# Fetching the low part of the first-layer expert weights from DRAM instead of subtracting it in each tile

**Profiler page.** One profiled execution on the slowest core, in us unless ns is written; L12 is line 12 of the kernel. 1 busy time (PEld: TensorE's weight loads), 2 busy tenths in 40 slices (PEclk: granted clock), 3 DMA queues, 4 the chain that ended last, 5 costly groups with the idle time before them and its releaser, 6 DMA issues. The chain is left out here.

```text
span 736.1 us, 16008 instructions
## 1 busy us (share of the span) xinstructions
PE 621.8 (84%) x4415; PEld 587.0 (80%) x4416; DVE 550.7 (75%) x1190; ACT 358.8 (49%) x791; POOL 429.6 (58%) x437
## 2 busy tenths in 40 slices
PE   4999999976999984688887999899889889899980
PEld 4999999973778763678787988799889889888870
DVE  6786655532687777398887888998899899899960
ACT  0132000001665564456665677667767676666740
POOL 3256500000057777888886677677677767676763
PEclk9999999999999985689999999999999999999995
DMA  8721000008237744545544344344434444343432
GB/s 287 172 77 54 1 0 0 0 0 243 79 120 234 231 152 137 196 124 123 131 81 75 60 84 83 61 80 66 83 60 84 73 71 79 64 81 63 86 37 35
DMA packets 58791, 69.27 MB, mean 94 GB/s; under 512 B 13074, under 2 KB 45019, under 8 KB 58636
## 3 DMA queue, kind: packets, MB, share of 16 engines
q0 software_dynamic: 21344, 27.65, 21.4%
q1 hardware_dynamic: 37420, 41.31, 19.2%
HBM read 32.05 MB, written 36.87 MB: 94 GB/s over the span
## 5 line engine op out<-in xcount | busy, mean ns | idle before, releaser
L508 POOL DMA_INDIRECT out_dram<-arena,y_row x112 | 186.0, 1661 | 35.7 <-issue 34.6
L488 POOL DMA_INDIRECT routed<-arena,dest x98 | 98.5, 1005 | 149.9 <-DVE dest L796 121.6
L1116 PE MATMUL bank<-xth,w1cur 128*128 128x256 f32 x448 | 135.7, 303 | 59.0 <-DVE xtl L908 46.3
L616 ACT ACTIVATE hbuf<-bank,b1cur 128x256 f32<-128x256 f32 x224 | 99.5, 471 | 137.5 <-PE bank L1118 137.5
L1007 PE MATMUL bank<-arena 125*98 125x64 bf16 x800 | 147.1, 363 | 4.6 <-DVE arena L696 4.6
L1007 PEld LDWEIGHTS bank<-arena 125*98 125x98 bf16 x800 | 146.8, 281 | 4.7 <-DVE arena L696 4.7
L1116 PEld LDWEIGHTS bank<-xth,w1cur 128*128 128x128 f32 x448 | 89.4, 199 | 69.8 <-issue 68.0
L1132 PE MATMUL bank<-w2h,hth 128*128 x448 | 130.7, 292 | 2.0 <-DVE htl L919 2.0
L1117 PE MATMUL bank<-xtl,w1cur 128*128 128x256 f32 x448 | 130.5, 291 | 0.0
L1118 PE MATMUL bank<-xth,w1cur 128*128 128x256 f32 x448 | 130.3, 291 | 0.0
L1133 PE MATMUL bank<-w2l,hth 128*128 x448 | 126.3, 282 | 0.0
(11 more groups left out here) (174 smaller groups left out, 1002.8 us busy)
## 6 DMA issues: line engine op xcount, KB each, us to landing
xg<-routed SPq DMA_DIRECT2D x56, 259.0 KB, 3.1
arena<-in_x_dram SPq DMA_DIRECT2D x6, 896.0 KB, 7.4
w1r<-in_L_ffn_W_dram SPq DMA_DIRECT2D x2, 2048.0 KB, 12.9
hbuf<-in_L_ffn_W_dram SPq DMA_DIRECT2D x8, 512.0 KB, 6.4
out_dram<-arena SPq DMA_DIRECT2D x7, 512.0 KB, 3.2
routed<-pad_rows SPq DMA_DIRECT2D x9, 259.0 KB, 4.0
out_dram<-arena SPq DMA_DIRECT2D x6, 384.0 KB, 2.6
out_dram<-arena,y_row POOLq DMA_INDIRECT x112, 4.0
```

The costliest lines, as they stand in the source:

```text
L488: pool.indirect_dma_start(out=routed[:, :], out_offset=bass.IndirectOffsetOnAxis(dest[0:rows, g % RINGS, k, j:j + 1], 0), in_=ring[g % RIN ...
L508: pool.indirect_dma_start(out=out[:, :], out_offset=bass.IndirectOffsetOnAxis(y_row[:, q, h:h + 1], 0), in_=ybuf[:, q % 2, h, :], in_offse ...
L616: act.activation(hbuf[:, b, m, :], bank[2 + 2 * b + m // 2][:, (m % 2) * TILE:(m % 2 + 1) * TILE], ACT.Gelu, bias=b1cur[:, b, m:m + 1]).th ...
L1116: pe.matmul(o, w1cur[:, b, 0, cols], xth[:, b, k, :], start=(k == 0), stop=False)
```

**Old kernel.**

| what | value |
|---|---|
| time, median of 3 (lowest, highest) | 738.77 us (738.15, 742.01) |
| profiled execution: span of its instructions | 736.1 us (its own device time is not listed apart from the three) |
| TensorE (PE) busy | 84% |
| VectorE (DVE) busy | 75% |
| GpSimd (POOL) busy | 58% |
| ScalarE (ACT) busy | 49% |
| PE busy, 500 to 600 us | 88.78 us |
| mean granted TensorE clock, 500 to 600 us | 1.00 |
| DMA engines, mean busy share, 500 to 600 us | 0.44 |

**Task.**

```python
x = x + gnn(layernorm(x), dst, node_vec)          # degree histogram, 256->256->256
xn = layernorm(x) * gamma + beta
top_vals, top_idx = top_k(xn @ Wr + br, 2)
w = softmax(top_vals)
for e in range(8):                                 # D = 256, H = 512
    h   = gelu(xn @ W1[e] + b1[e])                 # first layer
    y_e = h @ W2[e] + b2[e]                        # second layer
    y   = y + y_e * w_full[..., e, None]
out = x + y
```

**Patch.** Early in the kernel, where the second-layer weights are split, the low part of all eight first-layer weight blocks is now made too (ScalarE copies the high part, GpSimd subtracts all 1024 columns) and SyncE stores it to a DRAM tensor of eight blocks, 128 x 1024 float32 each. In the expert phase both subtractions are gone. ScalarE issues a DMA that fetches the low block of the slot two ahead (512 KB), and still copies the high part. `layer1` waits for the fetch and for the copy. A new semaphore covers the small bias copy.

```diff
+        w1_low_parts = nc.dram_tensor("w1_low_parts", (E * P, EW), F32).ap()
 # sync, early loop over experts (and two more after it)
+                    sp.wait_ge(S["w1_low"], 2 * i + b - 1)
+                    sp.dma_start(w1_low_parts[bass.ds((2 * i + b - 2) * P, P), :],
+                                 w1cur[:, b, 1, :].bitcast(F32)).then_inc(w1_stored[b], 16)
 # gpsimd, early loop over experts
+                    pool.wait_ge(S["w1_high"], e + 1)
+                    pool.tensor_tensor(w1cur[:, b, 1, :], w1r[:, bass.ds(e * EW, EW)], w1cur[:, b, 0, :].bitcast(F32), ALU.subtract).then_inc(S["w1_low"], 1)
 # gpsimd, expert phase
-            def low_weights(s, b, n):
-                pool.wait_ge(S["wcur_high"], s + 1)
-                carry_waits(n)
-                e = pool.value_load(slot_ei[0:1, bass.ds(s, 1)], min_val=0, max_val=E - 1)
-                pool.tensor_tensor(w1cur[:, b, 1, H:EW], w1r[:, bass.ds(e * EW + H, H)], w1cur[:, b, 0, H:EW].bitcast(F32),
-                                   ALU.subtract).then_inc(S["wcur_low1"], 1)
-            low_weights(0, 0, 1)
-            low_weights(1, 1, 2)
-            scatter(GROUPS - 2, 0, 4)
-            low_weights(2, 0, 3)
-            low_weights(3, 1, 4)
-            scatter(GROUPS - 2, 4, GROUP)
+            scatter(GROUPS - 2)
...
             for s in range(8):
-                send_y(s, s % 4, 2 * s + 5)
-                low_weights(s + 4, s % 2, 2 * s + 6)
+                send_y(s, s % 4, s + 1)
                 if s < GROUP:
                     scatter(GROUPS - 1, s, s + 1)
 # scalar, early
+                act.copy(w1cur[:, b, 0, :], w1r[:, bass.ds((2 * i + b) * EW, EW)]).then_inc(S["w1_high"], 1)
 # scalar, expert phase
+            def load_weights(s, b, e):
                 if later(s, 2):
                     act.wait_ge(S["h_ps"], KH * (s - 1))
+                act.dma_start(w1cur[:, b, 1, :].bitcast(F32), w1_low_parts[bass.ds(e * P, P), :]).then_inc(w1cur_in[b], 16)
...
                 gelu(s, b, 3)
+                if to_come > 2:
+                    e = act.value_load(slot_ei[0:1, bass.ds(s + 2, 1)], min_val=0, max_val=E - 1)
+                    load_weights(s + 2, b, e)
 # vector, expert phase
-                dve.tensor_copy(b1cur[:, b, :], b1t[:, bass.ds(e * KH, KH)])
-                dve.wait_ge(S["wcur_high"], s + 1)
-                dve.tensor_tensor(w1cur[:, b, 1, 0:H], w1r[:, bass.ds(e * EW, H)], w1cur[:, b, 0, 0:H].bitcast(F32),
-                                  ALU.subtract).then_inc(S["wcur_low0"], 1)
+                dve.tensor_copy(b1cur[:, b, :], b1t[:, bass.ds(e * KH, KH)]).then_inc(S["b1_ready"], 1)
 # tensor
-                pe.wait_ge(S["wcur_low0"], s + 1)
-                pe.wait_ge(S["wcur_low1"], s + 1)
+                pe.wait_ge(S["wcur_high"], s + 1)
+                pe.wait_ge(w1cur_in[b], next_in - 16 * b)
```

More of the change, by code:

```diff
@@ L37 @@
     beta_bc_ready w1_in b1_in b2_in mix_ps mix_copied mix_split mix_placed wrg_ready
-    w2_high w2_low onehot onehot_used degree sqrt_in sqrt_out feats_ready feat_kept
+    w1_high w1_low w2_high w2_low onehot onehot_used degree sqrt_in sqrt_out feats_ready feat_kept
     pool_step dve_step
     hid_ps hid_ready gnn_ps x1_ready stats_ready var_ready std_ready norm_ready
-    u_ready ut_ps ut_ready logit_ps logits_read mask_ready pos_ps dest_ready fill_ready early_table late_table
-    pads_sent wcur_high wcur_low0 wcur_low1
+    u_ready ut_ps ut_ready logit_ps logits_read mask_ready pos_ps dest_ready fill_ready early_table late_table wcur_high
+    pads_sent
     xt_ps xn_ready xth_ready xt_ready lead_step lead_ready tanh_ready weight_ready h_ps h_ready hth_first hth_second htl_ready
-    y_ps yb_ready y_ready y_sent carried
+    b1_ready y_ps yb_ready y_ready y_sent carried
 """.split()
@@ L247, in gnn_ffn_kernel @@
         xg_in = [sem(f"s_xg_in{r}") for r in range(2)]
+        w1cur_in = [sem(f"s_w1cur_in{r}") for r in range(2)]
+        w1_stored = [sem(f"s_w1_stored{r}") for r in range(2)]
         block = ctx.enter_context(nc.Block())
@@ L331, in _ @@
                                  w2_dram[bass.ds(2 * i + b, 1)].rearrange("a p k d -> p (a k) d")).then_inc(stage_w2[b], 16)
+                    sp.wait_ge(S["w1_low"], 2 * i + b - 1)
+                    sp.dma_start(w1_low_parts[bass.ds((2 * i + b - 2) * P, P), :],
+                                 w1cur[:, b, 1, :].bitcast(F32)).then_inc(w1_stored[b], 16)
+            for b in range(2):
+                sp.wait_ge(S["w1_low"], E - 1 + b)
+                sp.dma_start(w1_low_parts[(E - 2 + b) * P:(E - 1 + b) * P, :],
+                             w1cur[:, b, 1, :].bitcast(F32)).then_inc(w1_stored[b], 16)
             sp.wait_ge(S["mix_split"], 1)
@@ L510, in send_y @@
                                             compute_op=ALU.add).then_inc(S["y_sent"], 16)
-            def low_weights(s, b, n):
-                pool.wait_ge(S["wcur_high"], s + 1)
-                carry_waits(n)
-                e = pool.value_load(slot_ei[0:1, bass.ds(s, 1)], min_val=0, max_val=E - 1)
-                pool.tensor_tensor(w1cur[:, b, 1, H:EW], w1r[:, bass.ds(e * EW + H, H)], w1cur[:, b, 0, H:EW].bitcast(F32),
-                                   ALU.subtract).then_inc(S["wcur_low1"], 1)
-            pool.wait_ge(S["w1_in"], 16 * KD)
-            pool.wait_ge(S["early_table"], 1)
-            low_weights(0, 0, 1)
-            low_weights(1, 1, 2)
-            scatter(GROUPS - 2, 0, 4)
-            low_weights(2, 0, 3)
-            low_weights(3, 1, 4)
-            scatter(GROUPS - 2, 4, GROUP)
+            scatter(GROUPS - 2)
             for t in LAST_STORES:
@@ L539, in _, with high_parts @@
                 for q in range(4):
-                    send_y(4 * i + q, q, 8 * i + 2 * q + 5)
-                    low_weights(4 * i + q + 4, q % 2, 8 * i + 2 * q + 6)
+                    send_y(4 * i + q, q, 4 * i + q + 1)
             for q in range(4):
-                send_y(SLOT_TILES - 4 + q, q, 2 * SLOT_TILES - 3 + q)
+                send_y(SLOT_TILES - 4 + q, q, SLOT_TILES - 3 + q)
         @block.scalar
         def _(act):
-            with act.Fori(0, E // 2) as i:
+            def high_parts(i, b):
+                act.wait_ge(stage_w2[b], 16 * i + 16)
+                act.copy(w2h[:, bass.ds((2 * i + b) * EW, EW)], stage[b]).then_inc(S["w2_high"], 1)
+                act.wait_ge(S["w1_in"], 16 * KD)
+                if later(i, 1):
+                    act.wait_ge(w1_stored[b], 16 * i)
+                act.copy(w1cur[:, b, 0, :], w1r[:, bass.ds((2 * i + b) * EW, EW)]).then_inc(S["w1_high"], 1)
+            for b in range(2):
+                high_parts(0, b)
+            with act.Fori(1, E // 2) as i:
                 for b in range(2):
-                    act.wait_ge(stage_w2[b], 16 * i + 16)
-                    act.copy(w2h[:, bass.ds((2 * i + b) * EW, EW)], stage[b]).then_inc(S["w2_high"], 1)
+                    high_parts(i, b)
             act.wait_ge(S["small_in"], 32)
@@ L605, in tanh, with high_weights @@
                 act.activation(half_tanh[:, b, :], lead[:, b, 1, :], ACT.Tanh, scale=0.5).then_inc(S["tanh_ready"], 1)
-            def high_weights(s, b, e):
+            def load_weights(s, b, e):
                 if later(s, 2):
                     act.wait_ge(S["h_ps"], KH * (s - 1))
+                act.dma_start(w1cur[:, b, 1, :].bitcast(F32), w1_low_parts[bass.ds(e * P, P), :]).then_inc(w1cur_in[b], 16)
+            def high_weights(b, e):
                 act.copy(w1cur[:, b, 0, :], w1r[:, bass.ds(e * EW, EW)]).then_inc(S["wcur_high"], 1)
@@ L613, in gelu @@
                 act.wait_ge(S["h_ps"], KH * s + m // 2 * 2 + 2)
+                if m == 0:
+                    act.wait_ge(S["b1_ready"], s + 1)
                 if later(s, 2):
@@ L646, in expert_step @@
                 if to_come > 2:
-                    e = act.value_load(slot_ei[0:1, bass.ds(s + 2, 1)], min_val=0, max_val=E - 1)
-                    high_weights(s + 2, b, e)
+                    high_weights(b, e)
             act.wait_ge(S["early_table"], 1)
-            act.wait_ge(S["w1_in"], 16 * KD)
+            for b in range(2):
+                act.wait_ge(w1_stored[b], 16 * E // 2)
             for s in range(2):
                 e = act.value_load(slot_ei[0:1, s:s + 1], min_val=0, max_val=E - 1)
-                high_weights(s, s, e)
+                load_weights(s, s, e)
+                high_weights(s, e)
             for s in range(2):
@@ L891, in leads, with first_bias @@
                 dve.scalar_tensor_tensor(lead[:, b, 1, :], lead[:, b, 0, :], 2.0, gap, ALU.mult, ALU.subtract).then_inc(S["lead_ready"], 1)
-            def low_weights(s, b, e):
+            def first_bias(s, b, e):
                 if later(s, 2):
                     dve.wait_ge(S["h_ready"], KH * (s - 1))
-                dve.tensor_copy(b1cur[:, b, :], b1t[:, bass.ds(e * KH, KH)])
-                dve.wait_ge(S["wcur_high"], s + 1)
```

(18 more changed lines are left out.)

**Estimate beforehand.** It took GpSimd to limit the first eight expert slots and GpSimd's send loop to hold the later 48. Sum: 738.8 - 20 - 12 = about 707 us, range 690 to 728 us.

**Outcome.** The kernel now needs 0.98% more time.

| | before | after |
|---|---|---|
| time, median of 4 (lowest, highest) | 739.63 us (738.15, 742.01) | 747.52 us (745.98, 748.06) |
| ratio after / before, 95% interval | | 1.0098 [1.0076, 1.0121] |
| profiled execution: time, span | span 736.1 us | 748.06 us, span 746.3 us |
| VectorE busy, GpSimd busy | 75%, 58% | 59%, 48% |
| HBM read over the span | 32.05 MB | 61.41 MB |

The account below looks back on a forecast made before the run.

Parts of the forecast that it names:

- step 1: Early splitting and storing, under the degree count where GpSimd has time to spare: claimed to cost 0.
- step 2: Expert phase's start and first eight slots: removing GpSimd's subtractions and fences wins 16 us plus about 6, taken as 20.
- step 3: Later 48 slots: send loop 6.6 us against about 7.2, landings lengthened by fetches; wins 0.25 us each, 12 us.
- The forecast's own way to end slower: Expert phase: fetches lengthen landings from 4.0 to 5.4 us, send loop takes 8.0; 757 us; chance of slower 0.09.

**Why the prediction was wrong.**

It said 707 us, 690 to 728; the kernel took 747.5 us, 1.0% more than before. The main cause of the outcome is the early splitting: GpSimd's eight added subtractions hold up VectorE, TensorE waits 8 us longer for it (12.6 us for 4.6), and the stages behind the degree count start 9 to 10 us late. The gain forecast for the expert phase was almost all taken back, by the next gate and by the new traffic. Against the forecast about 10 us were lost in step 1 below, 18 in step 2 and 13 in step 3.

1. **That the early splitting and storing costs nothing, since GpSimd has time to spare under the degree count. This step failed, and it is enough to turn the sign.** GpSimd did have time to spare there, but its subtraction holds up VectorE: one-hot instructions of 0.7 to 1.0 us took 2.8 to 3.2 us while one ran. Twelve subtractions stood in a row from 40 to 75 us, and in them VectorE made a pair of one-hots in 5.9 us where TensorE used one up in 3.2. Put alone into the kernel before, the early part gave 1.0146 [1.0129, 1.0163]. With only the eight subtractions taken out of the kernel after, copies and stores kept, it took 737.7 us, 0.998 of before. The trace of before had the effect twice. In the early stage itself, a compare of 0.69 us took 2.90 us beside the second-layer subtractions, and TensorE did not wait, since these came in twos with pauses between. In the later slots, a VectorE subtraction of 0.69 us took 2.2 us beside GpSimd's. The Trainium skill, page "SBUF — State Buffer", section "Who interferes with whom", has it that a VectorE instruction with two SBUF inputs contends with a GpSimd instruction that reads SBUF, and that the contention is an exclusive lock. The trace agrees: the one-hot compares have two SBUF inputs, and each ends 0.55 or 0.83 us after a subtraction's end, a little less than it takes alone (0.68 or 0.97 us).

2. **That about 20 us are won at the start and in the first eight slots. This step failed: 1.5 us were won in those slots, and nothing ahead of them.** TensorE's wait of 10 us for the first low part did go. It came back at slot 2, 10.60 us for that slot's rows, since the loads of slot 2 and of the second-layer bias stand behind the fifth scatter group, which moved with the late start (from 299.27 to 308.82 us) and not with the removed subtractions. GpSimd, freed, waited 7.80 us for slot 0's result. With slots 2 and 3 loaded ahead of that gate the first send came 7.3 us sooner and the kernel took 736.7 us. In the eight slots the subtraction's 2 us became a wait: sends landed in 5.6 us for 4.4, so a slot took 8.3 us for 8.5. With the fetch cut to 1/16 of its bytes those eight slots took 59.2 us in place of 66.1.

3. **That 0.25 us a slot, 12 us, are won later. This step failed: the 47 later slots took 1.1 us more.** The mechanism was named rightly: the loop of the sends sets the slot, 0.66 us for fence and start, 1.87 us to the second issue, then the landing of the second send. This last term was mis-sized. The forecast's 0.25 us left about 4.4 us for it; from the second issue to the next fence the kernel after took 4.62 us on average, so that the loop came to 7.16 us, where the whole slot had stood at 7.14. With 64 of the 1024 columns fetched it took 4.08, and the slot 6.62, just the 6.6 that the prediction had worked out for the loop. Relieving VectorE and GpSimd is thus worth 0.5 us a slot, and the fetch takes 0.5 us.

4. **The forecast's own way to end slower**, that the landing grows to 5.4 us and the kernel takes 757 us, was the right direction by the wrong amount. Its sum kept the 20 us of step 2 and had no early cost, so that it lay within 10 us of the result only because its errors offset one another.

Of the 25.6 us that the small fetch won in the 47 later slots, the median slot (6.55 us for 6.99) makes up about 21. The rest lies in a few long slots of the kernel after. Matmuls of layers 1 and 2 took 0.28 us as a rule and 0.41 us, spaced 0.21 us for 0.12, in stretches in which the granted clock was at the lower level. Between 400 and 700 us 62 of 1,984 were of the long kind in the kernel after, 15 of 1,994 before, none with 64 or 512 columns or plain sends. That is about 6 us of TensorE's time (62 x 0.094), but no fence in the later slots was ended by TensorE's or ScalarE's work, nearly all by a landing, so it is not shown that they cost the kernel 6 us. What the trace shows is a way round: after such a stretch ScalarE issues the next fetch late, behind the second send and no longer ahead of it, and this send lands 2 us later. Timeline of the kernel after, GpSimd and ScalarE's queue, such a slot (6.26 us from the second issue to the next fence) and the one behind it (4.63 us):

```profile
472.56 2.04 POOL L520 DMA_INDIRECT out_dram<-arena,y_row  x1 [0.31 <-issue]
474.31 0.35 ACTq L613 DMA_DIRECT2D w1cur<-w_low_parts  x1
478.82 0.19 POOL L510 TENSOR_TENSOR fence<-fence 128x1 f32<-128x1 f32 x1 [4.22 <-DMA out_dram<-arena,y_row]
...
480.44 0.34 ACTq L613 DMA_DIRECT2D w1cur<-w_low_parts  x1
481.34 1.99 POOL L520 DMA_INDIRECT out_dram<-arena,y_row  x1 [0.30 <-issue]
485.97 0.19 POOL L510 TENSOR_TENSOR fence<-fence 128x1 f32<-128x1 f32 x1 [2.63 <-DMA out_dram<-arena,y_row]
```

The five slots between 8 and 50 with a fetch behind the second send took 8.7 us on average, the 38 others 7.0; in four of the five the clock had been low. No run tests this by itself, and it does not hold in every slot: with slots 2 and 3 loaded early, two slots with such a late fetch took only 6.4 and 6.5 us.

What stays open: how a fetch delays a send inside the DMA engines. The Trainium skill, page "DMA: Bandwidth & Descriptors", section "Queues, rings and completion order", says that each engine goes round its queues in turn, a packet at a time. By that a send's packets would stand behind fetched ones; the runs show that the delay grows with the bytes at the same number of packets, 144 a fetch, but not the order of the packets.

**What to carry to other kernels.**

Time to spare on one engine is no free room if its instructions hold up a neighbour: look in the trace for VectorE instructions that are several times longer beside GpSimd's, and count what each new GpSimd instruction does to the engine that feeds the bottleneck. Short bursts with pauses were hidden by four buffers here; twelve subtractions in a row were not. Before work is traded for DMA traffic, find the loop whose period is a DMA's landing; here 0.5 MB a slot lengthened it by as much as two engines had been relieved. A wait taken off the head of a stage is worth only the distance to the next gate, so follow the chain to the second and third tile before booking it.

**What the runs showed of the hardware that was not expected.**

- Accumulating indirect sends are dear: with the sends writing and not accumulating, a send took 0.97 us to issue in place of 1.6, the slot fell from 7.16 to 6.05 us, and the software queue's share of the DMA engines in 450 to 650 us fell from 26.9% to 11.9% for more bytes (8.52 MB for 7.24).
- The bytes of the fetch cost more than in proportion: 13.8 us for the step from 64 to 512 of the 1024 columns and 21.2 us from 512 to 1024. The median slot grew in equal steps (6.55, 6.77, 6.99 us); the excess lies in a few slots of 8.3 to 9.0 us that only the full fetch has.
- A fetch beside two sends of one slot lengthens them unevenly: the first send's median landing rose from 3.84 to 5.29 us, the second's from 4.08 to 4.27. In the five slots in which the fetch was issued behind the second send, that send's fence came 6.2 us after its issue, for 4.5 in the others.
- TensorE's granted clock fell to the lower of its two levels (1.2 for 2.4 GHz) for single slots, in the middle of steady work. In the kernel after it fell at 469.9 us, after an idle stretch of 1.96 us. Not each such stretch was followed by it: 2.10 us at 525.9 us was not. Timeline of the kernel after, TensorE, then its row for 470 to 472 us (columns as PE, PEld, DVE, ACT, POOL busy with counts, PEclk in shares of full speed, DMA share, GB/s):

```profile
468.32 0.38 PE L1124 MATMUL bank<-xth,w1cur 128*128 128x256 f32 x1 [1.96 <-DVE xtl L917]
...
469.91 0.42 PE L1124 MATMUL bank<-xth,w1cur 128*128 128x256 f32 x1
```

```profile
470.00:472.00 2.00, 2.00 (x11) 2.00 (x11) 0.86 (x3) 1.46 (x3) 1.49 (x2) 0.50 0.01 2
```
